# Attention: two products and one sum in one group behind every fourth key block, and PSUM banks split two and four

### What is the reference?

```python
qh = q.reshape(Bb, n, N_HEADS, hd)
kh = k.reshape(Bb, n, N_HEADS, hd)
vh = v.reshape(Bb, n, N_HEADS, hd)
scores = jnp.einsum('bqhd,bkhd->bhqk', qh, kh) / np.float32(np.sqrt(hd))
bias = rel_table[_rel_bucket(n)]
scores = scores + jnp.transpose(bias, (2, 0, 1))[None]
attn = jax.nn.softmax(scores, axis=-1)
ctxv = jnp.einsum('bhqk,bkhd->bqhd', attn, vh).reshape(Bb, n, hid)
```

### What was edited?

Two products and one sum are issued together behind every step with t % 4 == 1 (from t = 5, and at t = 1 for the pair before), products one and sums up to three steps later than before. ScalarE copies the finished sums out three steps later. Score tiles turn through two PSUM banks in place of three, maxima through four in place of three.

```diff
-        RB = 3
+        ST_BANKS, UNIT_BANKS = 2, 4
...
-        st = lambda u, t, a: ps[:, (u * 2 * STEP + 2 * t + a) % RB, :]
-        s1 = lambda u, e: ps[:, RB + (u * UNITS + e) % RB, :]
+        st = lambda u, t, a: ps[:, (u * 2 * STEP + 2 * t + a) % ST_BANKS, :]
+        s1 = lambda u, e: ps[:, ST_BANKS + (u * UNITS + e) % UNIT_BANKS, :]
...
-                pe.wait_ge(unit_max, n * UNITS + (e - RB + 1 + U0) + START)
+                pe.wait_ge(unit_max, n * UNITS + (e - UNIT_BANKS + 1 + U0) + START)
...
-                pe.wait_ge(exp_done, n * (2 * STEP) + (2 * t + a - RB + 1 + E0) + START)
+                pe.wait_ge(exp_done, n * (2 * STEP) + (2 * t + a - ST_BANKS + 1 + E0) + START)
...
+            def finish(n, u, j):
+                product(n, u, 2 * j)
+                product(n, u, 2 * j + 1)
+
...
                     if t == 1 and begun:
-                        product(n - 1, (u - 1) % SETS, DUOS - 1)
-                    if t == 2 and begun:
-                        total(n - 1, QUADS - 1)
-                    if t % 2 == 1 and t >= 3:
-                        product(n, u, (t - 3) // 2)
-                    if t % 4 == 2 and t >= 6:
-                        total(n, (t - 6) // 4)
+                        finish(n - 1, (u - 1) % SETS, QUADS - 1)
+                        total(n - 1, QUADS - 2)
+                    if t % 4 == 1 and t >= 5:
+                        j = (t - 5) // 4
+                        finish(n, u, j)
+                        if j >= 1:
+                            total(n, j - 1)
+                        elif begun:
+                            total(n - 1, QUADS - 1)
...
-                    if t == 3 and begun:
+                    if t == 6 and begun:
                         take_sums(n - 1, NQC - 1)
...
-                    if t - 1 in TAKE_AT:
-                        take_sums(n, TAKE_AT[t - 1])
+                    if t - 4 in TAKE_AT:
+                        take_sums(n, TAKE_AT[t - 4])
```

More of the change, by code:

```diff
@@ L1074, in attention @@
         sx_out = [sem(f"sx_out{i}") for i in range(2)]
-        E0, A0, Q0, U0 = RB - 1, RING // 2 - 1, ADDED // 2 - 1, RB - 1
+        E0, A0, Q0, U0 = ST_BANKS - 1, RING // 2 - 1, ADDED // 2 - 1, UNIT_BANKS - 1
         held = sem("held4")
@@ L1226, in _ @@
                 pair(n, n % SETS)
-            product(PAIRS - 1, (PAIRS - 1) % SETS, DUOS - 1)
+            finish(PAIRS - 1, (PAIRS - 1) % SETS, QUADS - 1)
+            total(PAIRS - 1, QUADS - 2)
             total(PAIRS - 1, QUADS - 1)
```

### What did one profiled run look like?

One profiled execution on the slowest core, in us unless ns is written; L12 is line 12 of the kernel. 1 busy time (PEld: TensorE's weight loads), 2 busy tenths in 40 slices (PEclk: granted clock), 3 DMA queues, 4 the chain that ended last, 5 costly groups with the idle time before them and its releaser, 6 DMA issues. The chain is left out here.

```text
span 4226.0 us, 62615 instructions
## 1 busy us (share of the span) xinstructions
PE 3824.0 (90%) x17892; PEld 2270.9 (54%) x17892; DVE 2408.5 (57%) x4651; ACT 1562.4 (37%) x2665; POOL 1951.7 (46%) x964
## 2 busy tenths in 40 slices
PE   6689989779969999999999999999998459999998
PEld 2567777557744443444444444444442347888887
DVE  3343544434368877777778777787871663222222
ACT  1211111122204655556556555666667112112111
POOL 0034343333303665666656665666667453333333
PEclk8799999889968999999999999999999689999999
DMA  6523132144452220222221222222100961100000
GB/s 234 176 80 98 62 109 69 60 155 161 153 147 53 56 54 15 57 57 59 57 57 25 43 59 57 57 59 44 24 9 13 290 209 51 50 30 30 30 30 30
DMA packets 186271, 328.45 MB, mean 78 GB/s; under 512 B 54879, under 2 KB 69375, under 8 KB 177695
## 3 DMA queue, kind: packets, MB, share of 16 engines
q1 hardware_dynamic: 185997, 325.20, 26.9%
HBM read 215.56 MB, written 109.05 MB: 77 GB/s over the span
## 5 line engine op out<-in xcount | busy, mean ns | idle before, releaser
L1350 POOL TENSOR_TENSOR probs<-probs 128x1024 f32<-128x1024 f32 x512 | 1221.1, 2385 | 875.2 <-ACT probs L1251 875.2
L1251 ACT ACTIVATE probs<-ps 128x512 f32<-128x512 f32 x2048 | 1127.2, 598 | 775.1 <-PE ps L1172 461.4
L1288 DVE TENSOR_REDUCE mx<-ps 128x1 f32<-128x512 f32 x1344 | 885.5, 684 | 184.3 <-PE ps L1166 184.3
L1172 PE MATMUL ps<-q,k 128*128 128x512 f32 x2048 | 901.2, 446 | 42.7 <-ACT probs L1251 33.3
L1166 PE MATMUL ps<-k,q 126*128 126x512 f32 x2048 | 849.8, 428 | 52.2 <-DMA v<-v_d 32.0
L1172 PEld LDWEIGHTS ps<-q,k 128*128 128x128 f32 x2048 | 383.6, 189 | 815.6 <-ACT probs L1251 679.9
L1284 DVE CUSTOM_DVE_ANT_0 trash<-ps,wide 128x512 f32<-128x512 f32 x704 | 474.1, 686 | 157.6 <-PE ps L1166 129.6
L1182 PE MATMUL ps<-probs,v 128*32 128x512 f32 x4096 | 548.9, 608 | 6.0 <-ACT cx L1235 5.6
L1166 PEld LDWEIGHTS ps<-k,q 126*128 126x128 f32 x2048 | 405.3, 198 | 151.0 <-DVE mx L1284 47.6
L1309 DVE TENSOR_TENSOR ps<-ps,wt 128x256 f32<-128x256 f32 (+2 forms) x704 | 306.4, 439 | 145.3 <-PE ps L1172 136.9
L1858 POOL TENSOR_TENSOR u_lo<-u,u_hi 128x512 fp32r<-128x512 f32 x128 | 176.0, 1377 | 447.4 <-DVE u_hi L1808 447.4
(11 more groups left out here) (212 smaller groups left out, 4991.2 us busy)
## 6 DMA issues: line engine op xcount, KB each, us to landing
rb<-ratio_d SPq DMA_DIRECT2D x128, 128.0 KB, 3.0
q<-q_hi_d SPq DMA_DIRECT2D x32, 512.0 KB, 8.6
k<-k_hi_d SPq DMA_DIRECT2D x32, 512.0 KB, 11.2
ctx_t_d<-cx SPq DMA_DIRECT2D x128, 128.0 KB, 2.3
x<-x_d SPq DMA_DIRECT2D x16, 1024.0 KB, 6.5
xt<-in_x_t SPq DMA_DIRECT2D x8, 1024.0 KB, 8.9
xt<-in_x_chunks SPq DMA_DIRECT2D x8, 1024.0 KB, 7.7
y<-in_x_tiles SPq DMA_DIRECT2D x8, 1024.0 KB, 5.5
```

The source lines that it names most:

```text
L1172: pe.matmul(st(u, t, a), k[:, u, a, kt * P:(kt + 1) * P], q[:, u, a, qc * CH:(qc + 1) * CH], start=True, stop=True).then_inc(st_mm, 1)
L1251: act.activation(pe_ring[:, t % RING, a, :], st(u, t, a), ACT.Exp).then_inc(exp_done, 1)
L1288: dve.tensor_reduce(out, s1(u, e), AX.X, ALU.max).then_inc(unit_max, 1)
L1350: pool.tensor_tensor(pp[:, d % ADDED, :, :], pe_ring[:, 2 * d % RING, :, :], pe_ring[:, (2 * d + 1) % RING, :, :], ALU.add).then_inc(added, 1)
```

### How fast was the old version?

| what | before |
|---|---|
| time, median of 3 runs | 4225.34 us |
| span of the profiled execution | 4226.0 us |
| TensorE busy | 3824.0 us (90%) |
| VectorE busy | 2408.5 us (57%) |
| ScalarE busy | 1562.4 us (37%) |
| GpSimd busy | 1951.7 us (46%) |
| exponentials, line 1251 | 2048 of 598 ns |
| idle of ScalarE before them | 775.1 us |
| GpSimd additions, line 1350 | 512 of 2385 ns |
| mean granted TensorE clock | 0.946 |

### What happened to the run time?

Slower: a run takes 6.6% more time than it did.

The changed kernel takes 4508.24 us (median of 4 runs, 4502.13 to 4511.94); the kernel before took 4223.85 us beside it. The ratio is 1.0663, with a 95% interval of 1.0648 to 1.0678: slower by 284 us.

The account below looks back on a forecast made before the run. The prediction took TensorE to set the pace away from the diagonal band and VectorE inside it. It summed 4225 + 17 + 80 = 4322 us and predicted 4320 us, with 8 in 10 between 4225 and 4400 us.

Parts of the forecast that it names:

- the way from score matmul over exponential to the next score matmul: Attention, two score banks: a score matmul waits for the exponential two tiles earlier, about 1.3 us where TensorE needs 0.94 us.
- +0.1 us per cycle outside the band, 17 us: Attention away from the diagonal band: each of 168 cycles was to take 0.1 us longer, +17 us in all.
- three trips of 1.3 us: Cycle outside the band: three round trips from score matmul to exponential and back, about 1.3 us each.
- joined group of 2.8 to 3.0 us: Cycle outside the band: the narrow matmuls issued together were to last 2.8 to 3.0 us on TensorE.
- the last score and two maxima: Cycle outside the band: TensorE's remaining matmuls beside the trips and the joined group, put at 0.7 us.
- VectorE would run dry during the joined group: In the band: the group and next score last over 3.3 us, so VectorE idles 0.5 to 1.5 us where it did not.
- 0.9 us in 88 cycles, 80 us: In the band: VectorE's new idle time, taken as 0.9 us in each of 88 cycles, +80 us.
- two tiles of 1.02 us: In the band: VectorE holds at most two tiles of work, about 1.02 us each, when the joined group begins.
- all pairs to be alike: Whole attention: one cost per cycle was multiplied over 168 cycles outside the band and 88 inside it.
- GpSimd has slack: In the band: GpSimd, at 2.38 us per addition, has slack in either order.
- four maxima banks do not help: In the band: four maxima banks give VectorE no more work in hand, since each maximum is issued behind a score.
- The saving that was named: Joining three narrow groups removes two entries and exits, about 0.4 us of TensorE per cycle, perhaps 0.2 us more from overlap.

### Why was the prediction right about the direction and wrong about the size?

The change made the kernel 284 us slower (4508.24 us for 4223.85 us), all of it in attention. The main cause is that TensorE's lead over the other engines became too short for its new order. Both halves of the change do it. With the groups joined but three banks for scores and three for maxima the kernel took 4350.34 us, with the old order and two and four banks 4358.96 us, each against 4227.12 us: 123 and 132 us of the 284 us.

- The prediction said that two score banks put the way from score matmul over exponential to the next score matmul on TensorE's path. Right, and shown: away from the diagonal band scores of one head start 1.19 to 1.39 us apart where four matmuls need 0.94 us, and when ScalarE's two long-met waits were moved ahead of its wait for the score, the trip fell to 1.19 us and the cycle of four key blocks from 7.83 to 7.42 us.
- It sized this at +0.1 us per cycle outside the band, 17 us. This term failed: in the twelve looped pairs of heads it is +0.50 us in a plain cycle and +0.55 us on average (63.39 for 58.97 us in 8 cycles), 58 us over the first 14 of 16 pairs. Its three trips of 1.3 us were nearly right, 3.96 us in all for 3.9 us, and its joined group of 2.8 to 3.0 us is 2.71 us. What failed is the rest of the sum, "the last score and two maxima" at 0.7 us. From the last score of head 0 to the group there are four distances between starts and not three of 0.23 us, and they are 0.34, 0.25, 0.24 and 0.33 us long, 1.16 us in all. The prediction's own terms also add up to 7.4 to 7.6 us, and not to 7.3 to 7.6 us, which makes +0.1 us their lower end. In three pairs that are written out in the program and not looped, the trips are 1.2 us and the cycle is 7.43 us, +0.1 us. There the forecast number came out by luck, as the trips were shorter and the rest longer than it said.
- It said that in the band VectorE would run dry during the joined group. Right: it stands still for 1.86 us at a group, where before it was busy for the whole 8.17 us of a cycle. With the bias additions left out of both kernels the difference falls from 284 to 132 us, so 152 us hang on the band.
- It sized this at 0.9 us in 88 cycles, 80 us. This is the larger term and it failed on both factors. The 22 of 64 key blocks touch 7 of a pair's 16 cycles, 112 in all and not 88, and each lost 1.64 us; with the pauses at the pairs' ends that is 175 us over the first 14 pairs. VectorE did not hold two tiles of 1.02 us when the group began, as the prediction had it, but 1.37 us of work, against 3.24 us until the next score was there for it.
- It took all pairs to be alike. The last two lost 55 us, nearly twice as much as the others: in the last no maxima stand between the scores, TensorE had less to do in a trip, and a cycle went from 5.93 to 7.19 us.
- It said that GpSimd has slack. Right: its idle time behind the sums reached 725.0 us, but the profile of the changed kernel puts none of ScalarE's waits down to GpSimd's additions (29.2 us before).
- It said that four maxima banks do not help. Not wholly: once a pair, while VectorE closes the maxima (the last reduction, and their turning into rows for the next pair's scores), a cycle takes 8.09 us with four banks, 8.97 us before, and 10.2 to 12.2 us with three in the joined order in the looped pairs. That gain, 13 us over the first 14 pairs, is far too small. With four score banks and two maxima banks the kernel took 4547.68 us: the smaller count limits both kinds of matmul.
- The saving that was named, fewer changes between wide and narrow matmuls, is real. The three groups cost 2.71 us in one piece and about 1.0 us each alone, and with three score banks free cycles fell from 58.97 to 57.62 us per pair. The Trainium skill, "TensorEngine Tiling (Array Packing)", section "Key Properties", says that a change of tiling mode drains TensorE; the trace fits this, as a narrow matmul starts 0.32 us behind a wide one where a wide one starts 0.23 us behind.

Open: what makes the pauses at the ends of some pairs, which are some 11 us longer in all after the change, and, of the 152 us that hang on the band, how much is VectorE's standstill and how much the longer way of a score over the addition to its exponential (the first such trip behind a group took 1.98 us). No run took these two apart.

### What carries over to other kernels?

When narrow work on one engine is gathered into a longer group, the other engines must live through it on what they were given before: count the work that they still have when it begins against the length of the group plus the first result behind it, stage by stage. A ring of PSUM banks with n places sets a floor of one full trip (producer, latency, consumer, release) per n tiles; write the trip out from starts in the timeline, separately for each kind of step, count every matmul between the last trip and the group, and don't replace it by a mean. Where two kinds of matmul alternate in one program order, the smaller ring limits both. And look at the stretches that differ, here the last pairs and those outside the loop, before one cycle is multiplied by their number.

### What was not expected of the hardware?

- Two waits that had long been met, placed behind the wait that decides, went with a delay of ScalarE by 0.2 us in a loop, and with none in the same code written out. In the looped pairs an exponential started 0.73 us after its score matmul with them behind and 0.53 us with them ahead; in a pair written out it started 0.54 us after it with them behind. In the loop the numbers waited for are worked out from its counter, outside they are constants; that this makes the difference is likely, but no run shows it apart. On a ring of two it made 0.41 us of every 7.83 us.
- A stop of 2.7 us cost more than its length. With three banks for scores and three for maxima, TensorE stood that long once a pair while VectorE closed the maxima. In 11 of the first 14 pairs the granted clock was 0.78 to 0.88 on average over that cycle (in one of them 1.00, 2.4 GHz, before the stop and 0.50, 1.2 GHz, behind it), and the cycle took 11.1 to 12.2 us; in the other three it stayed at 1.00, and the cycle took 10.0 to 10.2 us.
